# Second attention and second experts of a transformer block: normalising after the transposition, earlier gathers, transposed down projection

### What does this kernel compute?

```python
x = L0_attn_query
x = _layernorm(x + _L0_attn_ref(x, ...))   # causal attention, 16 heads of 8
x = _layernorm(x + _L0_ffn_ref(x, ...))    # top-1 of 8 experts, squared relu
x = _layernorm(x + _L1_attn_ref(x, ...))   # 4 heads of 32, windows
x = _layernorm(x + _L1_ffn_ref(x, ...))    # each expert picks 512 tokens
```

```python
dx = sigmoid(relu(query) @ off_w.T @ lin2_w.T + lin2_b) * Lq + ws
scores = jnp.einsum('bld,bmd->blm', q, k) * scale
scores = jnp.where(win_mask[None, :, :] > dx, -1e+18, scores) + scores
attn = jax.nn.softmax(scores, axis=-1)
outs.append(jnp.einsum('blm,bmd->bld', attn, v))
```

```python
scores = jax.nn.softmax(xf @ gate_w.T, axis=-1)
vals, idx = jax.lax.top_k(scores.T, k)
y = xf[flat_idx].reshape(k, n, d)
y = (y - mu) * jax.lax.rsqrt(var + LN_EPS) * ln_w + ln_b
h = gelu(jnp.einsum('knd,nfd->knf', y, fc1s) + b1s)
out = jnp.einsum('knf,ndf->knd', h, fc2s) + b2s
xf = xf.at[flat_idx].add((out * kept_w[..., None]).reshape(k * n, d))
```

### What does the change do?

- attention1: psO is not divided before the transposition. ACT copies all of psO into oT (128x512). PE brings back per head 32 columns and 8 columns of that head's share of the gate product (idg becomes [128, 4, 40], block by block), and two small matmuls with `pick` bring back the four sums of each token. DVE takes the reciprocal of 8 sums per partition, multiplies the 320 columns (og), adds the residual (y3), sums the heads' gate shares (gsum) and adds xg (gl). Moments and roots of all batches stay in two shared arrays.
- choose1: SP first issues the 16 loads of the second experts' weights (256 KB each) into the arrays that the first experts used (fcs, pjs), then writes rows of nine numbers a token: half of pb in eight columns, and in the ninth the root that the experts' norm needs. POOL works that out after its constants from the shared moments and roots: the mean of a normed row is zero and its variance is root^2 times the variance before.
- experts1: normalising is one DVE multiply by the ninth number. Indices are taken from ids. Gathers of experts 0 to 2 go first, then for each e those of e+3 and the scatters of e, on four buffers. All weights are in place. The down projection has w2 as stationary operand (four matmuls of 512 columns, output transposed), ACT adds the bias, PE transposes back, DVE weights in one instruction. Loops are unrolled. PE's order is: transposes in of e+1, down of e, up of e+1, transposes out of e.

The diff, cut (semaphore names, arguments and plain renamings are left out):

```diff
-        wvg, idg = sb("wvg", [D, DG]), sb("idg", [D, DG])
+        wvg = sb("wvg", [D, DG])
+        PH = DH1 + E8
+        idg = sb("idg", [D, H1, PH])
+        pick = sb("pick", [128, H1])
...
-        rcT, oT = sb("rcT", [128, T]), sb("oT", [128, T])
+        oT = sb("oT", [128, 2 * T])
+        rc = sb("rc", [128, 2, H1, 1])
+        og = sb("og", [128, 2, H1, PH])
+        gsum = sb("gsum", [128, 2, E8])
...
+        moments, roots = A["moments"], A["roots"]
...
                 if F is not None:
                     pe.wait_ge(on_sb, F + 1)
                     if F >= 1:
-                        pe.wait_ge(gl_sb, F)
+                        pe.wait_ge(og_sb, F)
                     for t in range(2):
-                        last = mm(psM[:, T * t:T * t + DG], oT[:, 128 * t:128 * t + 128], idg[:], start=True, stop=True)
+                        mm(psM[:, T * t + SUMS:T * t + SUMS + H1], oT[:, T + 128 * t:T + 128 * t + 128], pick[:], start=True, stop=True)
+                    for t in range(2):
+                        last = mm(psM[:, T * t:T * t + H1 * PH], oT[:, 128 * t:128 * t + 128], idg[:].rearrange("p h c -> p (h c)"),
+                                  start=True, stop=True)
                     last.then_inc(otr_ps, 1)
...
-            a.copy(idg[:, D:DG], psZ[:, 8:16])
+            act.wait_ge(consts_dve, 1)
+            for h in range(H1):
+                a.copy(idg[32 * h:32 * h + 32, h, DH1:PH], psZ[32 * h:32 * h + 32, 8:16])
...
+                if F is not None:
+                    act.wait_ge(pv_done, F + 1)
+                    if F >= 1:
+                        act.wait_ge(otr_ps, F)
+                    a.copy(oT[:], psO[:]).then_inc(on_sb, 1)
...
-                if F is not None:
-                    dve.wait_ge(pv_done, F + 1)
-                    if F >= 1:
-                        dve.wait_ge(otr_ps, F)
-                    v.reciprocal(rcT[:], psO[:, T:2 * T]).then_inc(rc_sb, 1)
-                    dve.wait_ge(rc_sb, F + 1)
-                    v.tensor_tensor(oT[:], psO[:, 0:T], rcT[:], ALU.mult).then_inc(on_sb, 1)
...
-                    v.tensor_tensor(y3[F % 2][:], o[:, :, 0:D], x2b[F % 5][:], ALU.add).then_inc(y3_sb, 1)
-                    v.tensor_tensor(gl[F % 2][:], o[:, :, D:DG], xg[F % 5][:], ALU.add).then_inc(gl_sb, 1)
+                    v.reciprocal(rc[:, :, :, 0], o[:, :, SUMS:SUMS + H1]).then_inc(rc_sb, 1)
+                    dve.wait_ge(rc_sb, F + 1)
+                    if F >= 1:
+                        dve.wait_ge(gsum_sb, F)
+                    v.tensor_tensor(og[:], o[:, :, 0:H1 * PH].rearrange("p t (h c) -> p t h c", c=PH),
+                                    rc[:].broadcast_to([128, 2, H1, PH]), ALU.mult).then_inc(og_sb, 1)
+                    dve.wait_ge(og_sb, F + 1)
+                    v.tensor_tensor(y3[F % 2][:].rearrange("p t (h d) -> p t h d", h=H1), og[:, :, :, 0:DH1],
+                                    x2b[F % 5][:].rearrange("p t (h d) -> p t h d", h=H1), ALU.add).then_inc(y3_sb, 1)
+                    v.tensor_reduce(gsum[:], og[:, :, :, DH1:PH].rearrange("p t h e -> p t e h"), AX.X, ALU.add).then_inc(gsum_sb, 1)
+                    dve.wait_ge(gsum_sb, F + 1)
+                    v.tensor_tensor(gl[F % 2][:], gsum[:], xg[F % 5][:], ALU.add).then_inc(gl_sb, 1)
                     dve.wait_ge(y3_sb, F + 1)
                     if F >= 1:
                         dve.wait_ge(rstd3, F)
-                    norm(F, y3[F % 2], st3, mv3, ve3, n3_step, var3)
+                    norm(F, y3[F % 2], st3[:], moments[:, 2 * F:2 * F + 2, :], ve3[:], n3_step, var3)
...
-            sp.wait_ge(p_sb, 1)
-            sp.dma_start(scored.rearrange("(t p) e -> p t e", p=128), pb[:]).then_inc(pb_out, 16)
+            for e in range(E8):
+                sp.dma_start(w1[:, e], fc1T[e]).then_inc(w_in, 16)
+                sp.dma_start(w2[:, e], fc2T[e]).then_inc(w_in, 16)
+            sp.wait_ge(rows_sb, 1)
+            sp.dma_start(scored.rearrange("(t p) e -> p t e", p=128), rows[:]).then_inc(pb_out, 16)
...
+            g.tensor_tensor(var[:], A["roots"][:], A["roots"][:], ALU.mult).then_inc(var_sb, 1)
+            pool.wait_ge(var_sb, 1)
+            g.tensor_tensor(var[:], var[:], A["moments"][:, :, 1:2], ALU.mult).then_inc(var_sb, 1)
+            pool.wait_ge(var_sb, 2)
+            g.tensor_scalar(var[:], var[:], EPS, None, ALU.add).then_inc(var_sb, 1)
+            pool.wait_ge(var_sb, 3)
+            g.tensor_tensor(rows[:, :, E8:], var[:], A["mhalf"][:, 0:1, :].broadcast_to([128, NT, 1]), ALU.pow)
+            pool.wait_ge(p_sb, 1)
+            g.tensor_scalar(rows[:, :, 0:E8], pb[:], 0.5, None, ALU.mult).then_inc(rows_sb, 1)
...
+    AHEAD = 3
+    RING = AHEAD + 1
...
+            def gather(e):
+                if e >= RING:
+                    pool.wait_ge(o_sb, e - RING + 1)
                 for a in range(C):
+                    pool.indirect_dma_start(xg[e % RING][:, a, :], None, tab, bass.IndirectOffsetOnAxis(
+                        ap=ids[:, C * e + a:C * e + a + 1], axis=0)).then_inc(x_in[e % RING], 16)
+
+            def scatter(e):
+                pool.wait_ge(o_sb, e + 1)
+                if e >= 1:
+                    pool.wait_ge(added, 16 * C * e)
+                for a in range(C):
+                    pool.indirect_dma_start(acc, bass.IndirectOffsetOnAxis(ap=ids[:, C * e + a:C * e + a + 1], axis=0),
+                                            ot[e % 2][:, a, :], None, compute_op=ALU.add).then_inc(added, 16)
+
+            for e in range(AHEAD):
+                gather(e)
+            for e in range(E8):
+                if e + AHEAD < E8:
+                    gather(e + AHEAD)
+                scatter(e)
+            pool.wait_ge(added, 16 * C * E8)
...
+            def normed(e):
+                dve.wait_ge(x_in[e % RING], 16 * C * (e // RING + 1))
+                if e >= 2:
+                    dve.wait_ge(x_ps, e - 1)
+                x = xg[e % RING]
+                v.tensor_tensor(yn[e % 2][:], x[:, :, 0:D], x[:, :, R - 1:R].broadcast_to([128, C, D]), ALU.mult
+                                ).then_inc(yn_sb, 1)
+
+            def weighted(e):
+                dve.wait_ge(z_ps, e + 1)
+                if e >= 2:
+                    dve.wait_ge(added, 16 * C * (e - 1))
+                v.tensor_tensor(ot[e % 2][:], psZ[e % 2][:].rearrange("p (a d) -> p a d", d=D),
+                                xg[e % RING][:, :, D + e:D + e + 1].broadcast_to([128, C, D]), ALU.mult).then_inc(o_sb, 1)
+
+            normed(0)
+            for e in range(E8):
+                if e + 1 < E8:
+                    normed(e + 1)
+                weighted(e)
...
+            def down(e):
+                if e >= 1:
+                    pe.wait_ge(dT_sb, e)
+                for c in range(4):
+                    pe.wait_ge(h_sb, 4 * e + c + 1)
+                    last = mm(psD[:], w2[:, e, c, :], hT[e % 2][:, c, :], start=(c == 0), stop=(c == 3))
+                last.then_inc(d_ps, 1)
+
...
+            pe.wait_ge(w_in, 32 * E8)
+            transpose_in(0)
+            up(0)
+            for e in range(E8):
+                if e + 1 < E8:
+                    transpose_in(e + 1)
+                down(e)
+                if e + 1 < E8:
+                    up(e + 1)
+                transpose_out(e)
```

More of the change, by code:

```diff
@@ L1006, in scale_and_shift @@
             def scale_and_shift(ve, mv, rs, nr, step, b, done):
[L1007 removed]
+                g.tensor_tensor(rs, ve, A["mhalf"][:, 0:2], ALU.pow).then_inc(step, 1)
                 pool.wait_ge(step, b + 1)
@@ L1339, in choose1 @@
         pb = sb("pb", full)
+        rows = sb("rows", [128, NT, E8 + 1])
+        var = sb("var", [128, NT, 1])
         byx = sb("byx", [128, 2, E8, SEG])
@@ L1583, in experts1 @@
-        block = ctx.enter_context(nc.Block())
-        def iterations(eng, body, last=True):
-            body(None, Seq(0, 0))
-            body(Seq(0, 0), Seq(0, 1))
-            body(Seq(0, 1), Seq(0, 2))
-            with eng.Fori(1, E8 // 2 - 1) as j:
-                for k in range(2):
-                    body(Seq(j, k), Seq(j, k + 1))
-            body(Seq(0, E8 - 2), Seq(0, E8 - 1))
-            body(Seq(0, E8 - 1), None)
+        psX, psH, psD = psum("psX"), [psum(f"psH{c}") for c in range(4)], psum("psD")
@@ L1625, in body @@
-            def body(s, n, g):
-                if n:
-                    pool.wait_ge(var, n.n + 1)
-                    nc.gpsimd.tensor_tensor(rs[:], ve[:], A["mhalf"][:, 0:C], ALU.pow).then_inc(rstd, 1)
-                if g:
-                    gather(g)
-                if s:
-                    if later(s):
-                        pool.wait_ge(added[s.p], 16 * C * s.half)
-                    nc.gpsimd.tensor_copy(ixa[s.p][:], ids[:, bass.ds(C * s.n, C)]).then_inc(ixa_sb, 1)
-                    pool.wait_ge(ixa_sb, s.n + 1)
-                    pool.wait_ge(o_sb, s.n + 1)
-                    if later(s, 1):
-                        before = Seq(0, s.n - 1)
```

(42 more changed lines are left out.)

190 lines of the change are left out of this document (50 added, 140 removed).

### What did one profiled run look like?

One profiled execution on the slowest core, in us unless ns is written; L12 is line 12 of the kernel. 1 busy time (PEld: TensorE's weight loads), 2 busy tenths in 40 slices (PEclk: granted clock), 3 DMA queues, 4 the chain that ended last, 5 costly groups with the idle time before them and its releaser, 6 DMA issues. The chain is left out here.

```text
span 783.8 us, 16572 instructions
## 1 busy us (share of the span) xinstructions
PE 559.3 (71%) x5631; PEld 384.6 (49%) x5633; DVE 465.5 (59%) x1216; ACT 321.7 (41%) x685; POOL 403.4 (51%) x661
## 2 busy tenths in 40 slices
PE   3769999999998429999278888798101379888800
PEld 1325555555554219999256665565000246665600
DVE  1727878787874275555158999998588423121205
ACT  1036767677677104555135555554100022313106
POOL 7024656565545215442565888842600257777634
PEclk9959999999999758999669999999555557978955
DMA  4684678576500002223210222111100213434227
GB/s 115 140 184 99 131 169 149 130 136 138 113 16 11 22 7 65 67 67 54 69 31 28 67 66 54 54 30 41 35 0 0 68 29 66 85 60 90 25 30 201
DMA packets 72935, 57.69 MB, mean 74 GB/s; under 512 B 15608, under 2 KB 62624, under 8 KB 72864
## 3 DMA queue, kind: packets, MB, share of 16 engines
q1 hardware_dynamic: 64928, 47.72, 26.1%
q0 software_dynamic: 7936, 9.05, 6.6%
HBM read 36.95 MB, written 19.53 MB: 72 GB/s over the span
## 5 line engine op out<-in xcount | busy, mean ns | idle before, releaser
L578 DVE TENSOR_REDUCE a_mx<-a_psR 128x6 f32<-128x768 f32 x128 | 121.7, 953 | 55.1 <-PE a_psR L316 53.3
L492 ACT ACTIVATE a_pr<-a_psR 128x768 f32<-128x768 f32 x128 | 103.6, 810 | 72.4 <-PE a_psR L329 71.4
L245 POOL TENSOR_SCALAR_AFFINE_SELECT a_pr<-a_pr 128x512 f32<-128x512 f32 x128 | 80.2, 636 | 99.3 <-ACT a_pr L492 99.2
L756 POOL DMA_INDIRECT e_xt<-x1d,source x40 | 38.4, 960 | 54.1 <-PE e_psX L767 32.5
L1642 POOL DMA_INDIRECT acc<-e_ot,e_ixa x32 | 50.3, 1572 | 19.3 <-issue 10.7
L308 PE MATMUL a_psR<-a_maskA,identb 128*128 128x256 bf16 x256 | 52.6, 289 | 8.5 <-DMA a_ks<-qkd 7.9
L1707 ACT ACTIVATE e_hT<-e_psH,e_b 128x512 f32<-128x512 f32 x32 | 22.0, 687 | 65.8 <-PE e_psH L1727 64.6
L1007 POOL TENSOR_TENSOR a_rs<-a_ve,mhalf 128x2 f32<-128x2 f32 x32 | 22.8, 711 | 49.9 <-DVE a_ve L1255 48.8
L336 PE MATMUL a_psO<-a_pr,a_va 128*32 128x256 f32 x512 | 41.3, 394 | 8.7 <-POOL a_pr L245 6.3
L1743 PE MATMUL e_psY<-e_w,e_hT 128*128 128x128 f32 x256 | 44.7, 328 | 1.9 <-ACT e_hT L1707 1.5
L326 PE MATMUL a_psR<-a_qs,a_ks 50*128 50x256 bf16 x256 | 36.2, 280 | 12.4 <-DMA a_qs<-a_mlo 10.1
(11 more groups left out here) (295 smaller groups left out, 1420.6 us busy)
## 6 DMA issues: line engine op xcount, KB each, us to landing
qkd<-a_hml SPq DMA_DIRECT2D x16, 384.0 KB, 4.5
e_w<-in_fc SPq DMA_DIRECT2D x16, 256.0 KB
a_qs<-qkd SPq DMA_DIRECT2D x32, 96.0 KB
a_ks<-qkd SPq DMA_DIRECT2D x32, 96.0 KB
ys<-e_yt SPq DMA_DIRECT2D x40, 64.0 KB, 1.5
a_qs<-qkd SPq DMA_DIRECT2D x32, 64.0 KB
a_ks<-qkd SPq DMA_DIRECT2D x32, 64.0 KB
x1d<-a_x SPq DMA_DIRECT2D x16, 128.0 KB, 2.0
```

The source lines that it names most:

```text
L245: g.affine_select(out=diagonal, in_=diagonal, pattern=[[0, 4], [1, 128]], compare_op=ALU.is_ge, fill=0.0, base=0, channel_multiplier=-1).t ...
L492: a.activation(pr[s][:, :, 0:3, :].rearrange("p x k q -> p x (k q)"), psR[:, r:r + 2, 0:384], ACT.Exp).then_inc(probs, 1)
L578: v.tensor_reduce(mx[b % 2][:, :, 2 * u:2 * u + 35:17], psR[:, r:r + 2, 0:384].rearrange("p x (k c) -> p x k c", c=128), AX.X, ALU.max).th ...
L756: pool.indirect_dma_start(xt[n % 4][:], None, x1d, bass.IndirectOffsetOnAxis(ap=source[:, n:n + 1], axis=0)).then_inc(x_in[n % 4], 16)
```

### What were the times without the change?

| what | value |
|---|---|
| median of three runs | 785.24 us |
| the profiled execution | 785.63 us |
| its span in the profile | 783.8 us |
| PE busy in the span | 559.3 us (71%) |
| DVE busy | 465.5 us (59%) |
| POOL busy | 403.4 us (51%) |
| ACT busy | 321.7 us (41%) |
| mean granted TensorE clock | 0.845 |
| attention1 | 378.0 to 557.0, 179.0 us |
| choose1 | 557.0 to 617.3, 60.3 us |
| experts1 | 617.3 to 761.8, 144.5 us |
| finish | 761.8 to 783.8, 22.0 us |

### Did it help?

Faster: a run takes 4.4% less time than it did.

The changed kernel takes 749.84 us (median of 4 runs, 749.43 to 750.5) against 785.24: 0.9555 of the time before, 95% interval 0.9526 to 0.9585. It is faster by 35.4 us. I had forecast 763.6, faster by 21.6, with a range down to 751. The direction was right; the gain was larger than any case I had named.

A forecast was written before the change was run, and what follows sets the result against it. DVE was taken to bound attention1 and choose1, POOL experts1. From 785.6 us, attention1 -4, choose1 +4 and experts1 -22 gave 763.6 us; the range was 751 to 781.

The forecast's parts named there:

- What bounds each stage: DVE sets attention1's pace at 9.35 us a step, DVE's serial threshold search choose1's, POOL experts1's at 15.28 us an expert.
- attention1, the instructions: attention1, DVE: 2.12 us a step removed, 1.03 added by new reciprocal, multiply and reduction, so 1.1 gained.
- Two things take some of the 1.1 back: attention1: POOL may hold the y3 and gl additions (0.4 us), and POOL and PE come nearer; gain 0.7 a step.
- The alternative in the prediction: attention1: by the skill page DVE and descriptor generation do not hold each other; time some 5 us under forecast.
- 7.78 of 9.35 hides them: attention1: PE, busy 7.78 of 9.35 us a step, covers two new 4-column matmuls and 24 more columns in two others.
- attention1, the last steps: attention1's last three steps: ACT copies oT only after the x3 activations, a longer chain; 1.5 us each, 4.5 given back.
- so I take the hold ... +4: choose1: POOL's 5.2 us root holds one L1499 of DVE's search; +4 us, bounds 0 and +5.
- experts1, the pace: experts1: POOL's period falls from 15.28 to 12.6 us an expert, with 9.7 for the last three periods.
- experts1, the start: experts1: chain from 624.1 to scatter 0 takes 18.5 to 24.7 us; scatter 0 at 644.5, between 642.6 and 648.8.
- B: experts1: clock low for much of the stage, three of seven periods at 17.3 us; 781.6 us in all; chance 0.17.
- C: experts1: clock never rises, PE sets all seven periods; slower, 801.6 us in all; chance 0.07.
- D: attention1 gains nothing, DVE's gain met by POOL and the longer chain through ACT; 767.6 us in all; chance 0.12.

The follow-up runs named there:

- the multiplies: The changed kernel with twelve more multiplies of 128x256 on POOL in choose1, after the root, beside DVE's search: 753.55 us, ratio 0.9589.

### Why was the prediction right or wrong?

1. *What bounds each stage.* Right for all three: DVE in attention1, DVE's search in choose1, POOL in experts1. For the last a run shows it (the root put back on POOL cost what it lasts; the old PE work put back cost nothing), for the first two the rows.
2. *attention1, the instructions.* Right: 2.12 removed, and from 448.24 to 449.73 the new reciprocal, multiply, additions and reduction take 1.49 where the two old additions took 0.46, so 1.03 is added, as forecast.
3. *attention1, "Two things take some of the 1.1 back".* Wrong, and the larger half of this stage's error. I took 0.7 a step; the steady period fell by 1.21. I had moved the hold at L1282 onto the new additions. But a hold is a matter of what runs at the same time. The change moved the mask's limits off the gathers, 0.57 became 0.16, and the mask off POOL's addition, 2.29 us became 1.89; the y3 addition now stands beside POOL's root and takes 0.42. DVE's work fell by 1.88 a step, 1.09 of it instructions and 0.81 holds that ended. That these two went because of the new order, and not for another reason, is read from the rows; it was not tried by itself. The alternative in the prediction, a gain that stays at 1.1 a step, came nearer, but not for its reason: a gather and a DVE instruction with two SBUF inputs do hold each other here (1.32 us for a gather instead of 0.95), only now it is POOL that waits. What stopped the period at 8.14 is PE, which I had counted as covered ("7.78 of 9.35 hides them") without asking whether the new period would still cover 7.78 plus the new matmuls. Their price stood in the trace before, in two matmuls of one column (the profile counts each as two passes):

```profile
446.48 0.50 PE L1135 MATMUL a_psP<-a_weff,a_r2T 128*128 128x1 f32 x4
```

4. *attention1, the last steps.* Right in mechanism and nearly in size: between the last steady y3 and the last one it is 36.3 us (506.02 to 542.28) instead of 33.2 (519.11 to 552.26), +3.1 for +4.5, and the copy moved first took it away. Together, by the y3 additions: the first ten periods, not twelve, are 81.43 instead of 92.60 (-11.2; the first and the last of the old ones were 9.26 and 8.48), the steps ahead of them 2.2 shorter, the last steps 3.1 longer, and the way from the last y3 to `c_red` 0.8 longer: -9.4.
5. *choose1, "so I take the hold ... +4".* Wrong, the largest single error: it was -0.5. I took the row of a gather for that of a root. The Trainium skill, page "SBUF — State Buffer", section "Who interferes with whom", says that a DVE instruction with two SBUF inputs contends with a GpSimd instruction that reads SBUF; the multiplies agree (0.29 to 0.56 beside them), the root does not (0.16), and the measurement decides. The row that I used as the only one near was not near in kind, and my bound of 0 was the value. With 0 the forecast would have been 759.6. The profile after is 14.2 us under 763.6: attention1 gave 5.4 more than forecast, choose1 4.5, experts1 3.5 and finish 1.0, less 0.3 in the part up to attention1.
6. *experts1, the pace.* Right: 12.6 forecast, 12.62 to 13.30 measured, 9.6 at the end. The weight loads, put at nothing, held nothing: PE's wait before its first instruction of the stage (615.64) is for DVE's normalised rows.
7. *experts1, the start.* Mis-sized: 24.5 us from `ids` to scatter 0 instead of 27.6 (644.5 - 616.86). My chain from the arrival of the rows allowed 18.5 to 24.7 and took 20.4; it took 17.0 (614.80 to 631.75). The first up projection took 5.34, not 6.55, since the clock rose within it, both later streams ran at full clock, and some steps that I added overlap (the last gelu ends at 623.73, after the down projection has begun). Which part of the edit brought the 13.8 us of the start was not tried apart.
8. *The rivals.* B and C (low clock) did not come: the stage's mean clock is 0.83, and it was 1.00 from 622 to 668, the first five experts. D did not either. What I lacked was a rival on the good side: no case said that the new terms might all be free.
9. *finish, -1.0, and the part up to attention1.* Neither is edited. Over the kernels here finish takes 20.9 to 22.0 us and the first part 375.2 to 379.8; the cause stays open. Without finish's 1.0 the time would have lain just below the lower end of my range.

### What carries over to other kernels?

When a change takes work from the busiest engine of a pipeline, write the new period as the largest of all engines' new busy times, not as the old period less a part. Here PE's 7.78 plus 0.50 for its new matmuls gives some 8.3, more than DVE's 9.10 - 1.09 = 8.01; 8.14 was measured. A hold between two engines belongs to a moment, not to an instruction: ask what will stand beside it in the new order, and price it from a row of the same kind of work. And compare stages by borders that both kernels have, since a total mixes in the drift of stages that nobody touched.
